# Value matmuls in two halves, a new expert stage, and 24 unread matmuls at the head of each causal iteration

## The chip, the cores and the metric

The kernel runs on one core of one Trainium2 chip. The metric is device time in microseconds (us) of one execution; lower is better. Three runs of the kernel before gave 2105.77, 2119.68 and 2094.37 us, median 2105.77.

## The reference

Everything is float32. The input x is 4 batch rows of 1024 tokens with 128 channels. Two blocks follow each other:

```python
x = x + layernorm(attn(layernorm(x)))        # causal, 16 heads of 8, rotary positions, projections with biases
h = layernorm(x)
# inside the second block:
hn  = layernorm(h) * ln1_g + ln1_b
y   = h + softmax(q k.T / sqrt(8)) v @ wo + bo          # 16 heads, NOT causal
hn2 = layernorm(y) * ln2_g + ln2_b
idx = argmax(hn2 @ gate_w + gate_b)                     # one of 8 experts for each token
mid = relu(hn2 @ w1[idx] + b1[idx])                     # 128 -> 512
moe = mid @ w2[idx] + b2[idx]                           # 512 -> 128
x = x + layernorm(y + moe)
```

## The kernel before

**The iterations.** The attention part is a row of ten `iteration(k, ...)` calls with a barrier of all engines behind each. Iteration 0 only prepares, 1 to 4 do the causal attention of the four batch rows, 5 to 8 the full attention, and 9 only finishes. Each also prepares the next row's q, k and v (`prep`) and finishes the row before (`post`).

**A step.** An iteration with attention goes through 4 groups of 4 heads (`G`, `HG`), each cut into steps of one half (512 queries) and one key tile `kt` of 128 keys: 12 steps a group where causal, 16 where full. So there are 4 x 48 causal steps and 4 x 64 full ones, 448 in all. In a diagonal step of a causal group only the columns from `off` (0, 128, 256 or 384) on are computed. TensorE walks a step so: for head j = 0 to 3 the score matmul into one of three banks `stb` (L648), then one part of an item of side work (`item(mine[j // 2], j % 2)`), and after j = 2 `weigh(n - 2)`, the value matmuls of the step before last (L624): four heads, each 128 keys x 9 columns against up to 512 columns of `PT`, into rows 32j to 32j + 8 of the one bank `OB`. A float32 matmul gives two records, so there are 8 for a call.

**The other engines in a step.** ScalarE takes `stb` and writes the exponentials to `PT` (L726, three steps deep); where a chunk (group and half) is complete it copies `OB` to `OT` in `close(n - 2)`, after its third exponential. It waits for `av_done`, which `weigh` raises. GpSimd masks the diagonal tile of `PT` (L878) and raises `masked`. Each engine takes its instructions in a written order; semaphores join them.

**The item "max".** The row maximum for the next group is computed ahead: one unit is 128 queries of one head against 1024 keys (full) or fewer (causal), in two matmuls of up to 512 keys (L552) into one of two `slot` tiles, and one reduction on VectorE (L773 full, L769 causal). A score matmul uses rows 0 to 63 of the array and a max matmul rows 64 to 127. `plan` spreads the units and the projections over the steps by a table of VectorE costs. A full group has 32 units for 16 steps, two a step. The last full iteration has none in its last group.

**Placement.** After the attention one block counts the tokens of each expert, and GpSimd scatters all 4096 token rows, sorted, to `sorted_scratch` in 32 indirect DMAs (L1071), while SyncE loads the experts' weights to `W` (L1008). The last eight of these loads are `b1`, 16 bytes for a partition each. `w2` is loaded as 2048 contiguous bytes for a partition.

**The expert stage.** 40 slots of 128 rows go through a software pipeline, ten buffers deep (`PER`), written as (stage, lag) lists for each engine. PE: transpose (`turn`, L1239), 512 hidden channels (`hidden`, L1250, 4 matmuls, 8 records), `back` (L1260, 8 records). ACT: copy and relu. VectorE: the expert's weights from `W` to `WS` (L1148), biases, statistics, norm, residual. GpSimd: for each slot an addition and a power on one column (L1190, L1193), and the scatter to the output (L1202). SyncE reloads the buffer `XS[u]` once the scatter `rows_out[u]` of ten slots before has landed (L1115). In `hidden` the weights of one matmul are 128 columns, each four elements from the next: `WS[...].rearrange("c (p f) -> c f p", f=NF)[:, f, :]`.

Of the kernel before, what the change touches and what calls it, by code (L numbers as in the profile page):

```python
# [33 lines left out]
PER = 10  # L34
DEPTH = 3
ROUNDS = SLOTS // PER
DIGITS = 5
# [157 lines left out]
def build_kernel(nc, x, consts, tables, biases, masks, w1, b1, w2, b2, key_rows, no_token, before, token_ids, out):  # L195
# [16 lines left out]
    with ExitStack() as whole:  # L212
# [8 lines left out]
        for name, width in CONST_PARTS:  # L221
# [19 lines left out]
        halfneg = sb("halfneg", [P, NT])  # L241
        epsilon = sb("epsilon", [P, 1])
        LG = sb("LG", [P, NT, E])
# [11 lines left out]
        s_tokens = [sem(f"s_tokens{b}") for b in range(B)]  # L255
        s_before, s_sorted, w_in, counted, placed = (
            sem(n) for n in ("s_before", "s_sorted", "w_in", "counted", "placed"))
        s_cleared = sem("s_cleared")
# [104 lines left out]
        def iteration(k, a=None, prep=None, prep_b=None, post=None, post_b=None, clear=False):  # L363
# [60 lines left out]
            with nc.Block() as block:  # L424
# [114 lines left out]
                def _(pe):  # L539
# [69 lines left out]

                    def weigh(n):  # L610

                        g, half, kt, off, diag, last_kt, chunk = steps[n]
                        pe.wait_ge(exp_done, HG * (n + 1))
                        if diag:

                            pe.wait_ge(masked, sum(x[4] for x in steps[:n + 1]))
                        if kt == 0 and chunk >= 1:

                            pe.wait_ge(o_evacuated, chunk)
                        if chunk == 2 * (G - 1) and kt == 0:  # L620

                            pe.wait_ge(vg_done, 1)
                        for j in range(HG):
                            last = nc.tensor.matmul(OB[32 * j:32 * j + D + 1, off:HALF], VG[g][:, kt, j, :],  # L624
                                                    PT[:, n % DEPTH, j, off:HALF], start=(kt == 0),
                                                    stop=(kt == last_kt), skip_group_check=True)
                        last.then_inc(av_done, 1)

                    steps = [step for step, _ in ticks if step is not None]
                    n = 0  # L630
                    for step, items in ticks:
# [12 lines left out]
                        for j in range(HG):  # L644
                            m = HG * n + j
                            if m >= 3:
                                pe.wait_ge(exp_done, m - 2)
                            nc.tensor.matmul(stb[:, m % 3, off:HALF], KALL[LOW:LOW + ROWS, g % 2, j, kt * P:(kt + 1) * P],  # L648
                                             QALL[LOW:LOW + ROWS, g % 2, half, j, off:HALF],
                                             start=True, stop=True).then_inc(st_full, 1)  # L650
                            if j // 2 < len(mine):
                                item(mine[j // 2], j % 2)
                            if j == 2 and n >= 2:
                                weigh(n - 2)
                        for it in mine[2:]:
                            item(it)
                        n += 1
                    if n:
                        weigh(n - 2)
                        weigh(n - 1)  # L660

                @block.scalar
                def _(act):
# [51 lines left out]
                    for step, items in ticks:  # L715
# [242 lines left out]
        for b in range(1, B - 1):  # L958
# [33 lines left out]
        w_loads = [(W[:, :, 0:F], w1.rearrange("e c f -> c e f"))]  # L992
        w_loads += [(W[:, e, F:2 * F].rearrange("p (f c) -> p f c", f=NF), w2[e].rearrange("(p f) c -> p f c", f=NF))
                    for e in range(E)]
        w_loads += [(W[:, :, 2 * F:2 * F + C], b2.unsqueeze(0).to_broadcast([P, E, C]))]
        w_loads += [(W[:, e, 2 * F + C:WIDE], b1[e].rearrange("(p f) -> p f", f=NF)) for e in range(E)]

        with nc.Block() as block:
            @block.sync
            def _(sp):  # L1000
                sp.dma_start(BF[:], before).then_inc(s_before, 16)
                sp.dma_start(IDS[:], token_ids).then_inc(s_before, 16)
                for b in range(B):
# [8 lines left out]
            def _(pe):  # L1012
                pe.wait_ge(s_before, 32)
                for n in range(2):
                    nc.tensor.matmul(pR[:, n, 0:B * NT * E], BF[:, n, :], OH[:].rearrange("p b te -> p (b te)"),
                                     start=True, stop=True).then_inc(counted, 1)

            @block.vector
# [56 lines left out]
        end_iteration()  # L1075

        slot_mem = ExitStack()
        XS = sb("XS", [P, PER, ROW], F32, slot_mem)
# [32 lines left out]
        with nc.Block() as block:  # L1111
# [16 lines left out]
            def _(dve):  # L1128
# [47 lines left out]
                def finish(i, u, first):  # L1176
# [4 lines left out]

                pipeline(dve, [(add, 3), (bias, 1), (stats, 3), (fetch, 0), (grouped_in, 3), (norm, 4),
                               (aggregate, 3), (finish, 4)], look_up)

            @block.gpsimd
            def _(pool):
                def inverse(i, u, first):

                    pool.wait_ge(measured, i * PER + u + 1)
                    nc.gpsimd.tensor_tensor(rstd[:, u:u + 1], mv[:, u, 1:2], epsilon[:], ALU.add)\  # L1190
                        .then_inc(eps_added, 1)
                    pool.wait_ge(eps_added, i * PER + u + 1)
                    nc.gpsimd.tensor_tensor(rstd[:, u:u + 1], rstd[:, u:u + 1], halfneg[:, 0:1], ALU.pow)\  # L1193
                        .then_inc(inverted, 1)

                def finished_in(i, u, first):

                    pool.wait_ge(finished, i * PER + u + 1)

                def send(i, u, first):  # L1200

                    nc.gpsimd.indirect_dma_start(  # L1202
                        out=out_rows, out_offset=bass.IndirectOffsetOnAxis(ap=XS[:, u, 3 * C:].bitcast(U32), axis=0),
                        in_=YS[:, u, :], in_offset=None, bounds_check=B * T - 1, oob_is_err=False)\
                        .then_inc(rows_out[u], 16)

                pipeline(pool, [(finished_in, 4), (inverse, 3), (send, 4)])

# [24 lines left out]
            def _(pe):  # L1233
# [7 lines left out]
                def hidden(i, u, first):  # L1241
# [83 lines left out]
```

## Time and profile before

| | |
|---|---|
| median of 3 runs | 2105.77 us |
| profiled execution, its own time | 2109.31 us |
| its span | 2107.6 us |
| mean granted TensorE clock | 0.805 |
| busy PE / DVE / ACT / POOL | 80% / 59% / 47% / 20% |

The span by part, between the barriers: iteration 0 to 91 us; causal iterations 91 to 287, 492, 696 and 909; full iterations 909 to 1147, 1402, 1658 and 1881; iteration 9 to 1921; placement to 1980; expert stage to the end. A granted clock of 1.00 is 2.4 GHz and one of 0.50 is 1.2 GHz.

### The profile page before, as it was taken

What the parts mean: (1) busy time and instruction counts of PE and PEld (TensorE: products, weight loads), DVE (VectorE), ACT (ScalarE), POOL (GpSimd) and SP (SyncE); (2) the same over time, 40 slices, a digit from 0 to 9 for tenths busy, and PEclk for the clock granted to TensorE, in tenths of its full rate; (3) what the DMA queues carried; (4) which work ended last, traced back from release to release, by engine and by line L of the source; (5) the groups of instructions that cost most, each with busy time, mean ns of one, the idle gap of its engine ahead of it and who ended that gap; (6) DMA issues with size and microseconds to landing.
All of it is one profiled execution on the core that took longest, in us unless ns stands there. A gap on an engine that the chain in (4) does not pass through costs nothing. (4 is left out here: it accounts for less than half of the span.)

```text
span 2107.6 us, 25489 instructions
## 1 busy us (share of the span) xinstructions
PE 1678.6 (80%) x8428; PEld 732.8 (35%) x8428; DVE 1236.7 (59%) x2490; ACT 995.2 (47%) x2142; POOL 421.5 (20%) x676
## 2 busy tenths in 40 slices
PE   2688888788888888878888888888888888862398
PEld 1333333333333333323223233222332333311398
DVE  6655555555555545676766666676667666603265
ACT  0145543454445444455666555665556665650143
POOL 3022113211321222112000121001110002003476
PEclk8577657675768576789999998997889998985699
DMA  3314232323222432242314232121322321116631
GB/s 108 69 33 115 65 83 65 94 66 84 76 84 55 104 91 61 51 94 77 136 49 140 67 101 60 45 66 46 101 61 51 69 60 35 29 49 177 223 89 54
DMA packets 64323, 167.69 MB, mean 80 GB/s; under 512 B 8085, under 2 KB 40088, under 8 KB 59816
## 3 DMA queue, kind: packets, MB, share of 16 engines
q1 hardware_dynamic: 60872, 157.70, 28.1%
q0 software_dynamic: 3328, 8.41, 1.1%
q8 instruction: 69, 1.13, 0.2%
q14 instruction: 54, 0.44, 0.1%
HBM read 113.64 MB, written 59.28 MB: 82 GB/s over the span
## 5 line engine op out<-in xcount | busy, mean ns | idle before, releaser
L726 ACT ACTIVATE PT<-stb 128x512 f32<-128x512 f32 (+3 forms) x1792 | 879.5, 553 | 814.2 <-PE stb L648 810.0
L552 PE MATMUL slot<-KALL,QALL 64*128 64x512 f32 (+3 forms) x1792 | 755.7, 499 | 209.0 <-DVE NM L773 87.2
L773 DVE TENSOR_REDUCE NM<-slot 128x1 f32<-128x1024 f32 x512 | 604.7, 1219 | 302.6 <-PE slot L552 302.2
L648 PE MATMUL stb<-QALL,KALL 64*128 64x512 f32 (+3 forms) x1792 | 736.7, 494 | 54.7 <-ACT PT L726 39.7
L769 DVE CUSTOM_DVE_ANT_0 JUNK<-slot,TRI 128x128 bf16<-128x128 f32 (+7 forms) x512 | 372.8, 755 | 315.5 <-PE slot L552 314.7
L648 PEld LDWEIGHTS stb<-QALL,KALL 64*128 64x128 f32 x1792 | 343.3, 221 | 615.4 <-ACT PT L726 389.1
L624 PE MATMUL OB<-PT,VG 128*9 128x512 f32 (+3 forms) x3584 | 517.2, 656 | 1.6 <-POOL PT L878 1.6
L552 PEld LDWEIGHTS slot<-KALL,QALL 64*128 64x128 f32 x1792 | 351.1, 223 | 397.1 <-issue 279.2
L878 POOL TENSOR_SCALAR_AFFINE_SELECT PT<-PT 128x512 f32<-128x512 f32 x128 | 81.5, 636 | 607.0 <-ACT PT L726 603.6
L870 POOL TENSOR_SCALAR NMP<-NM 128x16 bf16<-128x16 f32 x64 | 13.0, 203 | 696.3 <-DVE NM L773 646.7
L624 PEld LDWEIGHTS OB<-PT,VG 128*9 128x9 f32 x3584 | 54.8, 90 | 132.9 <-ACT PT L726 85.0
L1250 PE MATMUL pH<-XTS,WS 128*128 128x128 f32 x320 | 81.2, 399 | 0.0
L1250 PEld LDWEIGHTS pH<-XTS,WS 128*128 128x128 f32 x320 | 77.7, 327 | 0.2 <-ACT XTS L1216 0.2
L1225 ACT ACTIVATE MID<-pH,WS 128x128 f32<-128x128 f32 x160 | 45.6, 368 | 62.1 <-PE pH L1250 62.1
L579 PE MATMUL slot<-XT,CONST 128*128 128x512 f32 x96 | 58.5, 745 | 8.2 <-DVE NM L769 7.1
L1148 DVE COPY WS<-W 128x1156 f32 x40 | 29.8, 746 | 48.6 <-issue 48.6
L670 ACT COPY OT<-OB 128x512 f32<-128x512 f32 x64 | 37.5, 586 | 41.8 <-PE OB L624 41.0
L1239 PE MATMUL pX<-CONST,XS 128*128 128x128 f32 x40 | 11.5, 286 | 56.4 <-DMA XS<-sorted_scratch 56.4
L1202 POOL DMA_INDIRECT out_dram<-YS,XS x40 | 48.0, 1199 | 7.5 <-issue 7.5
L598 PE MATMUL slot<-CONST,NUM 128*128 128x128 f32 x128 | 23.0, 353 | 30.6 <-DVE NUM L786 17.5
L1216 ACT COPY XTS<-pX 128x128 f32<-128x128 f32 x40 | 11.2, 280 | 69.5 <-PE pX L1239 69.5
L1260 PE MATMUL pY<-WS,MID 128*128 128x128 f32 x320 | 42.4, 276 | 0.3 <-ACT MID L1225 0.3
(111 smaller groups left out, 832.2 us busy)
## 6 DMA issues: line engine op xcount, KB each, us to landing
KALL<-k_scratch SPq DMA_DIRECT2D x128, 256.0 KB
QALL<-q_scratch SPq DMA_DIRECT2D x128, 256.0 KB
heads_scratch<-OT SPq DMA_DIRECT2D x32, 512.0 KB, 11.8
q_scratch<-parts SPq DMA_DIRECT2D x32, 256.0 KB, 4.1
k_scratch<-kparts SPq DMA_DIRECT2D x8, 1024.0 KB, 12.3
sorted_scratch<-in_no_token SPq DMA_DIRECT2D x8, 962.5 KB
XS<-sorted_scratch SPq DMA_DIRECT2D x40, 192.5 KB, 2.4
NUM<-heads_scratch SPq DMA_DIRECT2D x8, 512.0 KB, 5.0
```

The lines of the kernel that those rows point to most:

```text
L552: last = nc.tensor.matmul(slot(it)[:, c:e], w, KALL[HIGH:HIGH + ROWS, g % 2, j, c:e], start=True, stop=True)
L579: last = nc.tensor.matmul(o[:, c:c + HALF], wgt[f"{name}{prep}"], XT[:, c:c + HALF], start=True, stop=True)
L624: last = nc.tensor.matmul(OB[32 * j:32 * j + D + 1, off:HALF], VG[g][:, kt, j, :], PT[:, n % DEPTH, j, off:HALF], start=(kt == 0), stop=(k ...
L648: nc.tensor.matmul(stb[:, m % 3, off:HALF], KALL[LOW:LOW + ROWS, g % 2, j, kt * P:(kt + 1) * P], QALL[LOW:LOW + ROWS, g % 2, half, j, off: ...
L726: nc.scalar.activation(PT[:, n % DEPTH, j, off:HALF], stb[:, m % 3, off:HALF], ACT.Exp, scale=SCALE).then_inc(exp_done, 1)
L769: emptied(nc.vector.tensor_tensor_reduce(out=JUNK[:, slot_of(it) % 2, 0:keys], in0=slot(it)[:, 0:keys], in1=TRI[:, T - keys:T], scale=-1.0 ...
L773: emptied(nc.vector.tensor_reduce(NM[:, half, at:at + 1], slot(it)[:, 0:keys], AX.X, ALU.max, negate=True), it)
L878: nc.gpsimd.affine_select(own, own, [[0, HG], [1, P]], ALU.is_ge, 0.0, base=0, channel_multiplier=-1).then_inc(masked, 1)
L1202: nc.gpsimd.indirect_dma_start(out=out_rows, out_offset=bass.IndirectOffsetOnAxis(ap=XS[:, u, 3 * C:].bitcast(U32), axis=0), in_=YS[:, u, ...
L1225: last = nc.scalar.activation(MID[:, u % 2, f * P:(f + 1) * P], pH[:, u % 2, f * P:(f + 1) * P], ACT.Relu, bias=WS[:, u % DEEP, at:at + 1])
L1250: last = nc.tensor.matmul(pH[:, u % 2, f * P:(f + 1) * P], w_f, XTS[:, u % 2, :], start=True, stop=True)
L1260: last = nc.tensor.matmul(pY[:, u % 2, 0:C], MID[:, u % 2, f * P:(f + 1) * P], WS[:, u % DEEP, F + f * C:F + (f + 1) * C], start=(f == 0), ...
```

## The change

Three independent edits.

*The value matmuls in two halves.* `weigh(n, part)` does columns 0 to 255 as part 0 and 256 to 511 as part 1. Part 0 of step n - 1 stands behind head 3 of step n, and part 1 of step n - 2 behind head 1; before, all of step n - 2 stood behind head 2. Part 0 carries the waits, part 1 raises `av_done`. ScalarE's `close` moves from behind its third exponential to behind its second. Where `off` is 256 or more, part 0 only waits.

*The 24 matmuls.* At the head of iterations 1 to 4 TensorE runs 24 bf16 matmuls, 128 x 128 against 256 columns, into `OB`, which nobody reads.

*The expert stage and its loads.* `w2` and `b1` are laid out so that hidden channel f * 128 + p lies on partition p. The weights of a `hidden` matmul are then 128 contiguous columns, `w2` comes in pieces of 512 bytes, and `b1` comes in one DMA of 32 rows, is transposed by TensorE and copied by ScalarE. GpSimd's addition and power are done for two slots at once, and so are the two scatters, one lag later (5 in place of 4).

```diff
+WARM = 24
...
-        epsilon = sb("epsilon", [P, 1])
+        epsilon = sb("epsilon", [P, 2])
...
-                    def weigh(n):
+                    def weigh(n, part):
...
+                        left, right = (off, HALF // 2) if part == 0 else (max(off, HALF // 2), HALF)
+                        if part == 0:
+                            pe.wait_ge(exp_done, HG * (n + 1))
...
+                        if left >= right:
+                            return
                         for j in range(HG):
-                            last = nc.tensor.matmul(OB[32 * j:32 * j + D + 1, off:HALF], VG[g][:, kt, j, :],
-                                                    PT[:, n % DEPTH, j, off:HALF], start=(kt == 0),
+                            last = nc.tensor.matmul(OB[32 * j:32 * j + D + 1, left:right], VG[g][:, kt, j, :],
+                                                    PT[:, n % DEPTH, j, left:right], start=(kt == 0 and part == 0),
                                                     stop=(kt == last_kt), skip_group_check=True)
-                        last.then_inc(av_done, 1)
+                        if part:
+                            last.then_inc(av_done, 1)
...
+                    for _ in range(WARM if a == 1 else 0):
+                        nc.tensor.matmul(OB[:, 0:2 * P], idb[:], MASKS[:].rearrange("p a b -> p (a b)"), start=True,
+                                         stop=True)
...
-                            if j == 2 and n >= 2:
-                                weigh(n - 2)
+                            if j == 1 and n >= 2:
+                                weigh(n - 2, 1)
+                            if j == 3 and n >= 1:
+                                weigh(n - 1, 0)
...
+                            if j == 1 and n >= 2:
+                                close(n - 2)
                             if j == 2:
-                                if n >= 2:
-                                    close(n - 2)
                                 empty_slots(items)
...
-        w_loads += [(W[:, e, F:2 * F].rearrange("p (f c) -> p f c", f=NF), w2[e].rearrange("(p f) c -> p f c", f=NF))
+        w_loads += [(W[:, e, F:2 * F].rearrange("p (f c) -> p f c", f=NF), w2[e].rearrange("(f p) c -> p f c", f=NF))
...
-        w_loads += [(W[:, e, 2 * F + C:WIDE], b1[e].rearrange("(p f) -> p f", f=NF)) for e in range(E)]
...
+                sp.dma_start(B1T[:], b1.rearrange("e (f p) -> (e f) p", p=P)).then_inc(b1_in, 16)
...
+                pe.wait_ge(b1_in, 16)
+                nc.tensor.transpose(pB[:, 0:E * NF], B1T[:], idf[0:E * NF, 0:E * NF]).then_inc(b1_turned, 1)
...
+                act.wait_ge(b1_turned, 1)
+                nc.scalar.copy(W[:, :, 2 * F + C:WIDE], pB[:, 0:E * NF].rearrange("p (e f) -> p e f", f=NF))\
+                    .then_inc(b1_set, 1)
...
-                pipeline(dve, [(add, 3), (bias, 1), (stats, 3), (fetch, 0), (grouped_in, 3), (norm, 4),
-                               (aggregate, 3), (finish, 4)], look_up)
+                pipeline(dve, [(add, 3), (bias, 1), (stats, 3), (fetch, 0), (grouped_in, 3), (norm, 5),
+                               (aggregate, 3), (finish, 5)], look_up)
...
+                    if u % 2 == 0:
+                        return
+                    pair = slice(u - 1, u + 1)
                     pool.wait_ge(measured, i * PER + u + 1)
...
+                    nc.gpsimd.tensor_tensor(rstd[:, pair], mv[:, pair, 1], epsilon[:], ALU.add).then_inc(eps_added, 2)
...
-                pipeline(pool, [(finished_in, 4), (inverse, 3), (send, 4)])
+                pipeline(pool, [(finished_in, 5), (inverse, 3), (send, 5)])
...
-                        w_f = WS[:, u % DEEP, 0:F].rearrange("c (p f) -> c f p", f=NF)[:, f, :]
+                        w_f = WS[:, u % DEEP, f * P:(f + 1) * P]
```

## Rows read from the trace of the kernel before

**Rows 1.** The page's slices: granted TensorE clock in 40 equal slices, tenths.
```profile
PEclk8577657675768576789999998997889998985699
```
**Rows 2.** Busy time by stretch: length, engines' busy us (records), clock, DMA share, GB/s.
```profile
91.00:287.00 196.00, 168.42 (x816) 68.87 (x816) 104.47 (x285) 90.75 (x209) 41.60 (x76) 0.69 0.26 66
...
696.00:909.00 213.00, 176.64 (x840) 73.69 (x840) 124.78 (x299) 93.36 (x211) 45.53 (x80) 0.70 0.30 76
909.00:1147.00 238.00, 199.43 (x1080) 71.41 (x1080) 166.97 (x203) 143.05 (x275) 25.42 (x48) 0.96 0.34 101
...
1658.00:1881.00 223.00, 193.64 (x1007) 68.51 (x1007) 122.35 (x150) 140.21 (x272) 16.61 (x31) 0.92 0.19 47
...
1980.00:2108.00 128.00, 115.85 (x680) 115.00 (x680) 79.33 (x280) 52.14 (x200) 78.39 (x120) 0.95 0.27 79
```
**Rows 3.** Timeline, one step of full iteration 5: start, length, engine, instruction, [idle before].
```profile
1065.09 0.50 PE L648 MATMUL stb<-QALL,KALL 64*128 64x512 f32 x1
...
1065.43 0.40 PE L648 MATMUL stb<-QALL,KALL 64*128 64x512 f32 x1
...
1065.63 2.07 ACT L726 ACTIVATE PT<-stb 128x512 f32<-128x512 f32 x4 [1.25 <-PE stb L648]
1065.66 2.36 DVE L773 TENSOR_REDUCE NM<-slot 128x1 f32<-128x1024 f32 x2 [0.96 <-PE slot L552]
...
1067.03 0.47 PE L552 MATMUL slot<-KALL,QALL 64*128 64x512 f32 x1 [0.26 <-DVE NM L773]
...
1067.43 1.05 PE L624 MATMUL OB<-PT,VG 128*9 128x512 f32 x8
...
1068.40 0.50 PE L648 MATMUL stb<-QALL,KALL 64*128 64x512 f32 x1
```
**Rows 4.** Timeline: half-wide value matmuls at full clock; an exponential without max units.
```profile
347.44 0.62 PE L624 MATMUL OB<-PT,VG 128*9 128x256 f32 x8
...
1875.47 2.06 ACT L726 ACTIVATE PT<-stb 128x512 f32<-128x512 f32 x4 [0.53 <-PE stb L648]
```
**Rows 5.** Timeline, head of causal iteration 1: first scores, value matmuls of two widths.
```profile
90.94 0.76 PE L648 MATMUL stb<-QALL,KALL 64*128 64x512 f32 x1 [3.44 <-PEq L297]
...
101.44 1.89 PE L624 MATMUL OB<-PT,VG 128*9 128x512 f32 x8
...
108.22 1.04 PE L624 MATMUL OB<-PT,VG 128*9 128x256 f32 x8
```
**Rows 6.** Busy time by stretch, the same place; columns as in Rows 2.
```profile
105.00:112.00 7.00, 7.00 (x39) 2.89 (x39) 3.47 (x11) 3.93 (x9) 3.42 (x7) 0.50 0.52 112
```
**Rows 7.** Chain that ended last, one expert slot: start, length, step.
```profile
2008.45 1.86 PE pH L1250 x8
2010.31 0.89 PE pY L1260 x8
2011.20 0.11 PE pX L1239
```
**Rows 8.** Groups by line on GpSimd: busy us, mean ns, idle before.
```profile
L1202 POOL DMA_INDIRECT out_dram<-YS,XS x40 | 48.0, 1199 | 7.5 <-issue 7.5
...
L930 POOL TENSOR_TENSOR rstd<-rstd,halfneg 128x8 f32<-128x8 f32 x20 | 33.4, 1672 | 1.7
...
L1193 POOL TENSOR_TENSOR rstd<-rstd,halfneg 128x1 f32<-128x1 f32 x40 | 23.7, 593 | 3.1
```
**Rows 9.** DMA issues of the expert stage: KB each, median us to landing.
```profile
XS<-sorted_scratch SPq DMA_DIRECT2D x40, 192.5 KB, 2.4
...
out_dram<-YS,XS POOLq DMA_INDIRECT x40, 2.6
```
**Rows 10.** Timeline of the placement: weight loads, last scatter, first load of the expert stage.
```profile
1957.36 13.71 SPq L1008 DMA_DIRECT2D W<-in_b  x9
...
1971.34 0.96 POOL L1071 DMA_INDIRECT sorted_scratch<-TOK,spoti  x1 [0.30 <-issue]
...
1979.88 4.12 SPq L1115 DMA_DIRECT2D XS<-sorted_scratch  x9
```

More of the change, by code:

```diff
@@ L255, in build_kernel @@
         s_tokens = [sem(f"s_tokens{b}") for b in range(B)]
-        s_before, s_sorted, w_in, counted, placed = (
-            sem(n) for n in ("s_before", "s_sorted", "w_in", "counted", "placed"))
+        s_before, s_sorted, w_in, counted, placed, b1_in, b1_turned, b1_set = (
+            sem(n) for n in ("s_before", "s_sorted", "w_in", "counted", "placed", "b1_in", "b1_turned", "b1_set"))
         s_cleared = sem("s_cleared")
@@ L608, in item @@
                             {"turn": do_turn, "side": do_side}[it[0]](it)
-                    def weigh(n):
+                    def weigh(n, part):
                         g, half, kt, off, diag, last_kt, chunk = steps[n]
[L613 to L622, printed above, removed]
+                        left, right = (off, HALF // 2) if part == 0 else (max(off, HALF // 2), HALF)
+                        if part == 0:
+                            pe.wait_ge(exp_done, HG * (n + 1))
+                            if diag:
+                                pe.wait_ge(masked, sum(x[4] for x in steps[:n + 1]))
+                            if kt == 0 and chunk >= 1:
+                                pe.wait_ge(o_evacuated, chunk)
+                            if chunk == 2 * (G - 1) and kt == 0:
+                                pe.wait_ge(vg_done, 1)
+                        if left >= right:
+                            return
                         for j in range(HG):
-                            last = nc.tensor.matmul(OB[32 * j:32 * j + D + 1, off:HALF], VG[g][:, kt, j, :],
-                                                    PT[:, n % DEPTH, j, off:HALF], start=(kt == 0),
+                            last = nc.tensor.matmul(OB[32 * j:32 * j + D + 1, left:right], VG[g][:, kt, j, :],
+                                                    PT[:, n % DEPTH, j, left:right], start=(kt == 0 and part == 0),
                                                     stop=(kt == last_kt), skip_group_check=True)
-                        last.then_inc(av_done, 1)
+                        if part:
+                            last.then_inc(av_done, 1)
                     steps = [step for step, _ in ticks if step is not None]
+                    for _ in range(WARM if a == 1 else 0):
+                        nc.tensor.matmul(OB[:, 0:2 * P], idb[:], MASKS[:].rearrange("p a b -> p (a b)"), start=True,
+                                         stop=True)
                     n = 0
@@ L658, in _ @@
                     if n:
-                        weigh(n - 2)
-                        weigh(n - 1)
+                        weigh(n - 2, 1)
+                        weigh(n - 1, 0)
+                        weigh(n - 1, 1)
                 @block.scalar
@@ L1016, in _ @@
                                      start=True, stop=True).then_inc(counted, 1)
+                pe.wait_ge(b1_in, 16)
+                nc.tensor.transpose(pB[:, 0:E * NF], B1T[:], idf[0:E * NF, 0:E * NF]).then_inc(b1_turned, 1)
+            @block.scalar
+            def _(act):
+                act.wait_ge(b1_turned, 1)
+                nc.scalar.copy(W[:, :, 2 * F + C:WIDE], pB[:, 0:E * NF].rearrange("p (e f) -> p e f", f=NF))\
+                    .then_inc(b1_set, 1)
             @block.vector
@@ L1075, in build_kernel @@
         end_iteration()
+        turned_once.close()
         slot_mem = ExitStack()
@@ L1187, in inverse @@
                 def inverse(i, u, first):
+                    if u % 2 == 0:
+                        return
+                    pair = slice(u - 1, u + 1)
                     pool.wait_ge(measured, i * PER + u + 1)
-                    nc.gpsimd.tensor_tensor(rstd[:, u:u + 1], mv[:, u, 1:2], epsilon[:], ALU.add)\
-                        .then_inc(eps_added, 1)
+                    nc.gpsimd.tensor_tensor(rstd[:, pair], mv[:, pair, 1], epsilon[:], ALU.add).then_inc(eps_added, 2)
                     pool.wait_ge(eps_added, i * PER + u + 1)
-                    nc.gpsimd.tensor_tensor(rstd[:, u:u + 1], rstd[:, u:u + 1], halfneg[:, 0:1], ALU.pow)\
-                        .then_inc(inverted, 1)
+                    nc.gpsimd.tensor_tensor(rstd[:, pair], rstd[:, pair], halfneg[:, 0:2], ALU.pow)\
+                        .then_inc(inverted, 2)
                 def finished_in(i, u, first):
-                    pool.wait_ge(finished, i * PER + u + 1)
+                    if u % 2:
+                        pool.wait_ge(finished, i * PER + u + 1)
                 def send(i, u, first):
[L1202 to L1205, printed above, removed]
-                pipeline(pool, [(finished_in, 4), (inverse, 3), (send, 4)])
+                    for v in (u - 1, u) if u % 2 else ():
+                        nc.gpsimd.indirect_dma_start(
+                            out=out_rows, out_offset=bass.IndirectOffsetOnAxis(ap=XS[:, v, 3 * C:].bitcast(U32), axis=0),
+                            in_=YS[:, v, :], in_offset=None, bounds_check=B * T - 1, oob_is_err=False)\
+                            .then_inc(rows_out[v], 16)
+                pipeline(pool, [(finished_in, 5), (inverse, 3), (send, 5)])
             @block.scalar
```

3 lines of the change are left out of this document (added).

## The prediction

> **What bounds the kernel now.** I read the granted clock in slices first [rows 1]: 5 to 8 tenths through the causal iterations, 9 to 10 through the full ones. Then the busy time by iteration [rows 2]: TensorE is busy for 168.4 of 196 us in a causal iteration and for 199.4 of 238 us in a full one; VectorE, ScalarE and GpSimd are far from full. TensorE sets the pace, but it is not simply full: in a full step ScalarE waits 1.25 us and VectorE 0.96 us for it [rows 3].
>
> The timeline of that step shows why. Its period is 2.36 + 0.96 = 3.32 us. The first matmul of the second max unit starts at 1067.03, as soon as VectorE has given a slot back. The value matmuls start 0.40 us later and hold TensorE for 0.97 us, to 1068.40. Only then does the unit's second matmul run, and VectorE has been out of work since 1068.02. The loop is reduction 1.18, wake-up 0.18, first matmul 0.40, value matmuls 0.97, second matmul with its latency 0.57: 3.30 us. So what binds a full step is a block of value matmuls inside a two-slot exchange, not the work of any engine.
>
> **The halves, full iterations.** The new order puts heads 0 and 1 with both matmuls of unit one, then half the value matmuls, then heads 2 and 3 with both matmuls of unit two, then the other half. Nothing stands inside a unit any longer. A score and a max matmul run side by side, so each half of the step costs TensorE a pair (0.34, 1065.09 to 1065.43), the last pair up to the value matmuls (0.40), and a half-wide block: 0.62 us as recorded against 1.05 for the full width, and as the full one holds the engine 0.08 less than recorded, 0.54 [rows 3, 4]. Twice 1.28 is 2.56 us. VectorE needs 2.36, ScalarE 2.07. So TensorE binds at 2.56, and 0.76 us a step goes. The steps with two max units are 4 x 64 - 16 = 240: 182 us at most.
>
> Not all of it comes. 64 steps of 3.32 are 212 us, and the iterations take 238 to 256 [rows 2]: the rest lies in steps with projections, norms and late loads, which wait for other things. And two waits move nearer. ScalarE now copies `OB` behind its second exponential, and part 0 of the new chunk's first step waits for that copy behind head 3 of the same step, where it had a whole step before; by the periods above it is late by about 0.3 us, at 32 chunks 10 us. What stands behind it on TensorE is the next step's scores, and ScalarE for them. The last group's 16 steps without max units have only ScalarE's wait of 0.53 us to give [rows 4]; a second entry into the value matmuls costs most of that, I count nothing. Of 182 I take two thirds, **-120 us**; bounds -40 (the wait moves elsewhere in half of the steps and side work eats more) and -175.
>
> **A rule against it.** Going from scores to value matmuls takes 0.40 us where the next pair follows in 0.34 or less, so an entry costs some 0.06 to 0.16 us and each step now has two [rows 3]. The Trainium skill, TensorEngine Tiling (Array Packing), Key Properties, says that changing the tiling mode, unlike changing the tile, drains TensorE; a split that doubles the changes goes against that rule. By the rule alone the sum would be a loss; the trace agrees that there is a drain, and shows a wait several times its size.
>
> **The halves, causal iterations.** At half clock the engine is full: 7.00 of 7 us busy at 0.50 [rows 6]. There a split costs 2 x 1.04 - 1.89 = 0.19 us in the matmuls [rows 5] and up to 0.16 for the entry. Of 12 steps 8 are split (`off` below 256), 128 in all: +45 us at most. At full clock the gain of the full steps is to be had. With a mean clock of 0.69 to 0.70 [rows 2], 38% of the time is at full clock, some 73 of 192 steps, times 0.76: -55 us. In a diagonal step part 0 now waits for GpSimd's mask half a step earlier; the mask of 0.64 us follows the exponentials at once unless a norm or a split of maxima stands before it in GpSimd's order. I take **-10 us**, between -55 and +45.
>
> **The 24 matmuls.** TensorE starts its first score at once, having waited for nothing but the barrier [rows 5]. So nothing hides them: ScalarE waits for the scores, VectorE for the max matmuls, and behind these the whole iteration. 24 x 256 columns, a column a cycle at 1.2 GHz, are 5.1 us (my estimate; the score rate of 512 columns in 0.34 us at full clock, with its weight load, would give 8.2 at half clock; at 2.4 GHz throughout it is 2.6). Four times: +20 us. Against it, the clock is 0.50 at the head of the iteration though the engine is busy throughout [rows 5, 6], and dense matmuls over the whole array may raise it. Value matmuls at half clock take 1.89 for 1.05 us, but scores wait on others too, so I let work at full clock go 1.25 times as fast; 15 us of it in each iteration buys 3 us, 12 in all. Net **+8 us**, between -15 and +30.
>
> **The expert stage.** A slot costs 1.86 + 0.89 + 0.11 = 2.86 us on TensorE, and that chain is unbroken [rows 7]. `hidden` and `back` stream the same 8 records of 128 columns; what differs is that the weights of `hidden` are strided. Contiguous, they should take 0.89 us: 1.89 a slot. Now others bind. VectorE needs 79.3 / 40 = 1.98 us [rows 2]. GpSimd for a pair: addition 0.17, power between 0.59 (one column) and 1.67 (eight), some 0.75 for two, two scatters of 1.2 to 1.3, gaps 0.6: 4.2 us, 2.1 a slot [rows 8]; unpaired it would be 2.3. And a ring: with lag 5 and pairs the even slot's row leaves about seven slots and 1.1 us after its transpose, lands 2.6 us later, its buffer is reloaded in 2.4 and the issue takes 0.3 [rows 9]; 7p + 6.4 must fit into 10p, so p is at least 2.13. I take 2.2: 40 x 0.66 = **-26 us**; bounds p 2.5 (-14) and 1.98 (-35).
>
> **Placement.** The eight `b1` loads go; with `b2` they held the queue for 13.7 us. But the last scatter starts at 1971.34 whatever is loaded, one each 1.26 us, and the stage ends with its landing, 8.5 us before the first load of the next [rows 10]. A lighter queue may shorten the landing, four times as many pieces for `w2` may lengthen it: **-2 us**, between -5 and +4. The transpose and the copy of `b1` lie beside the scatters.
>
> **Sum.** -120 - 10 + 8 - 26 - 2 = -150 on the profiled execution's own 2109.3: 1959. That execution stands 3.5 us above the median of the runs; I predict **1957 us**.
>
> **Rivals.**
> - *The block was not the limit.* Once it is split, the slot exchange waits at another place (part 0 for the exponentials and the copy of `OB`, unit two for its slot), and only 0.25 us a step is won: 240 x 0.25 = 60 for 120, 2020 us. For it: causal steps and side work make up more than half of the time. Against: both waits of [rows 3] end at the same block. Chance 0.2.
> - *The clock comes up and stays.* The 24 matmuls, or simply denser work, keep the causal iterations at full clock as the full ones are. 62% of 818 us, 507 us, at 1.25 times the pace is 100 us less: 1860 us. The Trainium skill, TensorE: Matmul & The Clock Gate, Part 1, has the throttle released by sustained activity, and by that the warm-up should do it. Here the trace does not agree: 7.00 us of 7 busy at 0.50 [rows 6]. Chance 0.12.
> - *Slower: TensorE was full after all.* The price of a second entry and two weight loads, 0.3 us a step in 256 full steps (+77), 0.35 in 128 causal ones (+45), +20 for the 24 matmuls, -28 for the rest: 2223 us. It decides once the idle time of TensorE in a full step, 0.26 us ahead of the unit, and what the unpaired matmuls cost are less than the price; [rows 3] say that it is not. Chance 0.05.
> - *The expert stage keeps 2.86 us*, since the strided weights were not the cause: 26 us back, 1983; inside the range.
>
> **Chances and range.** Forecast 0.6 (its own range 1905 to 2010), the first rival 0.2, the clock 0.12, slower 0.05, no change 0.03. The range of 8 in 10 is 1893 to 2043. A change under 1% (21 us) is what a measurement of this kernel can hardly tell from none. Faster by over 1%: 0.92; within: 0.03; slower: 0.05.
>
> **What would show it.** In full iterations the steps with two units: 2.5 to 2.7 us from one score of head 0 to the next, VectorE's wait under 0.2 us, value groups of 8 records twice as many at 0.62 us. ScalarE's copy followed by a value matmul that waits for it. In causal iterations a head of 5 us with idle ScalarE, and the clock of the slices after it. `hidden` at 0.89 us, the slot at 2.1 to 2.3 us, with the reload or GpSimd as the releaser. Wrong if the full steps stay above 3 us, or if the causal iterations change by over 15 us each.

## The result and the profile after

| | before | after |
|---|---|---|
| median of 4 runs (range), us | 2112.7 (2094.4 to 2120.8) | 1873.0 (1859.6 to 1877.8) |
| profiled execution's span | 2107.6 | 1857.8 |
| iteration 0 | 90.8 | 89.4 |
| causal iterations 1 to 4 | 818.4 | 739.0 |
| full iterations 5 to 8 | 972.1 | 818.8 |
| iteration 9 | 40.1 | 40.0 |
| placement | 58.4 | 59.6 |
| expert stage | 127.8 | 111.0 |

The ratio is 0.8866 [0.8786, 0.8946]: 11% faster, more than predicted (1957, range 1893 to 2043). The stages are read between their barriers in the two profiles. Of 249.8 us the full iterations give 153.3 (predicted 120), the causal ones 79.4 (predicted 2, with the 24 matmuls), the expert stage 16.8 (predicted 26). The profiled execution of after lies 13.5 us under its median. Four other kernels with the same attention code, further down, have a causal part of 740 to 750, and eight others with the same code in the full iterations 819 to 826 there, so the stage gains above are at the favourable end by up to 11 us (causal) and 7 us (full).

The page's slices, the granted clock after:

```profile
PEclk8578787767787768788999799997989999975698
```

Against [rows 1] more slices of the causal iterations are at 7 and 8 where 5 to 7 stood. The busy time by stretch, columns as in [rows 2]: the first and last causal iteration, the first and last full one, the expert stage.

```profile
89.00:262.00 173.00, 156.05 (x1096) 67.60 (x1096) 105.20 (x285) 91.99 (x209) 41.68 (x76) 0.79 0.30 75
641.00:828.00 187.00, 165.99 (x1120) 71.53 (x1120) 124.55 (x299) 94.71 (x211) 45.59 (x80) 0.80 0.34 87
828.00:1032.00 204.00, 189.61 (x1592) 70.68 (x1592) 168.02 (x203) 148.55 (x275) 25.52 (x48) 0.95 0.38 111
1465.00:1647.00 182.00, 173.16 (x1519) 64.10 (x1519) 122.69 (x150) 145.62 (x272) 16.66 (x31) 0.99 0.23 58
1747.00:1858.00 111.00, 84.69 (x680) 79.75 (x680) 78.25 (x280) 53.63 (x200) 69.05 (x80) 0.92 0.32 91
```

TensorE's records rose by half in a full iteration, its busy time fell from 199.4 to 189.6 us, and the idle rest from 38.6 to 14.4.

A full step after, timeline of iteration 5 (columns as in [rows 3]):

```profile
995.74 4.72 ACT L739 ACTIVATE PT<-stb 128x512 f32<-128x512 f32 x8 [0.34 <-PE stb L658]
...
996.42 0.49 PE L658 MATMUL stb<-QALL,KALL 64*128 64x512 f32 x1
...
996.75 0.39 PE L658 MATMUL stb<-QALL,KALL 64*128 64x512 f32 x1
...
997.08 0.62 PE L630 MATMUL OB<-PT,VG 128*9 128x256 f32 x8
...
997.63 0.49 PE L658 MATMUL stb<-QALL,KALL 64*128 64x512 f32 x1
...
998.29 0.62 PE L630 MATMUL OB<-PT,VG 128*9 128x256 f32 x8
...
998.84 0.50 PE L658 MATMUL stb<-QALL,KALL 64*128 64x512 f32 x1
```

Half a step is 0.33 + 0.33 + 0.55 = 1.21 us and a step 2.42, where it was 3.32. The waits of 1.25 and 0.96 us in each step [rows 3] are gone: ScalarE waits 0.34 us once and then runs eight exponentials, two steps, without a gap, and VectorE's own timeline has 15 reductions without one.

```profile
994.93 18.07 DVE L786 TENSOR_REDUCE NM<-slot 128x1 f32<-128x1024 f32 x15
```

So two engines are now full at once, TensorE and VectorE, in the window of that one step:

```profile
996.42:998.84 2.42, 2.42 (x29) 0.83 (x25) 2.42 (x3) 2.17 (x5) 0.00 (x0) 1.00 0.49 102
```

The head of causal iteration 1, timeline:

```profile
89.53 4.51 PE L638 MATMUL OB<-MASKS,idb 128*128 128x256 bf16 x24 [3.44 <-PEq L298]
...
93.97 0.50 PE L658 MATMUL stb<-QALL,KALL 64*128 64x512 f32 x1
...
94.51 2.06 ACT L739 ACTIVATE PT<-stb 128x512 f32<-128x512 f32 x4 [22.75 <-PE stb L658]
```

ScalarE's first exponential starts 5.0 us behind the barrier, where before it was 0.8 us.

### The profile page after: what moved, and what is told of

The parts are those of the page before. It is cut to its first block and busy times, and to the rows that moved or that the text cites. A ratio compares the mean times of both kernels' runs of the same rounds, so it can differ in the third digit from the quotient of the medians.

```text
span 1857.8 us, 31791 instructions
## 1 busy us (share of the span) xinstructions
PE 1557.1 (84%) x11597; PEld 687.8 (37%) x11597; DVE 1242.5 (67%) x2490; ACT 1024.3 (55%) x2143; POOL 412.7 (22%) x636
## 5 line engine op out<-in xcount | busy, mean ns | idle before, releaser
L739 ACT ACTIVATE PT<-stb 128x512 f32<-128x512 f32 (+3 forms) x1792 | 913.6, 550 | 576.4 <-PE stb L658 532.6
L553 PE MATMUL slot<-KALL,QALL 64*128 64x512 f32 (+3 forms) x1792 | 695.3, 473 | 108.5 <-DVE NM L782 41.9
L630 PE MATMUL OB<-PT,VG 128*9 128x256 f32 (+1 forms) x6656 | 557.8, 412 | 8.7 <-ACT OT L683 4.0
L658 PEld LDWEIGHTS stb<-QALL,KALL 64*128 64x128 f32 x1792 | 321.1, 208 | 369.6 <-ACT PT L739 297.4
L553 PEld LDWEIGHTS slot<-KALL,QALL 64*128 64x128 f32 x1792 | 319.9, 214 | 258.8 <-issue 157.9
L630 PEld LDWEIGHTS OB<-PT,VG 128*9 128x9 f32 x6656 | 101.7, 89 | 303.8 <-issue 226.4
L1173 DVE COPY WS<-W 128x1156 f32 x40 | 29.9, 748 | 49.9 <-issue 49.8
L1279 PE MATMUL pH<-XTS,WS 128*128 128x128 f32 x320 | 45.3, 286 | 2.2 <-ACT XTS L1245 1.7
L698 ACT CAST NMT<-slot 48x128 f32<-48x128 bf16 x64 | 16.1, 252 | 54.4 <-PE slot L564 54.4
L1231 POOL DMA_INDIRECT out_dram<-YS,XS x40 | 44.1, 1101 | 8.8 <-issue 8.5
L942 POOL TENSOR_SCALAR rstd<-mv 128x8 f32<-128x8 f32 x20 | 5.0, 249 | 183.5 <-DVE mv L819 183.1
```

The lines of the kernel that those rows point to most:

```text
L553: last = nc.tensor.matmul(slot(it)[:, c:e], w, KALL[HIGH:HIGH + ROWS, g % 2, j, c:e], start=True, stop=True)
L630: last = nc.tensor.matmul(OB[32 * j:32 * j + D + 1, left:right], VG[g][:, kt, j, :], PT[:, n % DEPTH, j, left:right], start=(kt == 0 and p ...
L1231: nc.gpsimd.indirect_dma_start(out=out_rows, out_offset=bass.IndirectOffsetOnAxis(ap=XS[:, v, 3 * C:].bitcast(U32), axis=0), in_=YS[:, v, ...
```

## The experiments

All runs are kernels of one core, each timed beside the kernel before. Stage times are between barriers of one profiled execution each; "causal" is the sum of iterations 1 to 4, "full" that of 5 to 8. How far one profile can be trusted shows where kernels share their code in a stage: causal as in after 739.0 to 749.8 (five kernels), full as in after 818.8 to 826.0 (nine), expert stage as in after 110.3 to 112.1 and once 115.9 (eight).

| kernel | causal | full | expert | median | ratio [95%] |
|---|---|---|---|---|---|
| whole_j2 | 828.1 | 972.0 | 110.5 | 2106.4 | 0.9983 [0.9956, 1.0011] |
| split_j2 | 821.9 | 972.0 | 111.2 | 2099.4 | 0.9945 [0.989, 1.0] |
| whole_j1 | 794.1 | 867.5 | 112.1 | 1952.0 | 0.9225 [0.9164, 0.9286] |
| nowarm | 732.9 | 823.2 | 111.7 | 1866.1 | 0.8831 [0.8764, 0.8898] |
| fill2 | 766.3 | 822.6 | 115.9 | 1897.7 | 0.9028 [0.8967, 0.9089] |
| fill6 | 795.0 | 825.4 | 111.9 | 1921.8 | 0.9122 [0.9081, 0.9164] |
| whole_fill6 | 857.6 | 969.9 | 110.3 | 2132.0 | 1.0116 [1.0061, 1.0171] |
| unpaired | 749.8 | 820.4 | 122.0 | 1882.4 | 0.8959 [0.8894, 0.9024] |
| ring20 | 746.7 | 826.0 | 108.9 | 1870.5 | 0.8862 [0.881, 0.8915] |
| acthalf | 747.0 | 825.7 | 106.5 | 1869.0 | 0.8867 [0.881, 0.8924] |
| acthalf_unpaired | 740.2 | 825.7 | 112.4 | 1870.6 | 0.8877 [0.8811, 0.8942] |
| acthalf_ring20 | 726.6 | 818.8 | 99.0 | 1851.8 | 0.8799 [0.8745, 0.8854] |

**Place and width of the value matmuls.** Each of three kernels is the changed one with another order in `keys`; the cuts of code here and below are shortened. In the two kernels with j == 2, ScalarE's copy of `OB` also goes back behind its third exponential; what that move alone is worth was not tested.

```
# whole_j2: the order of before
-    if j == 1 and n >= 2: weigh(n - 2, 1)
-    if j == 3 and n >= 1: weigh(n - 1, 0)
+    if j == 2 and n >= 2: weigh(n - 2, None)   # full width
# whole_j1: the same with j == 1
# split_j2: weigh(n - 2, 0); weigh(n - 2, 1), both at j == 2
```

> The changed kernel with the value matmuls whole again and behind head 2, as before; the 24 matmuls and the new expert stage stay. Theory A (halves and their places made the gain in both kinds of iteration): full iterations back to 970 us in all, causal ones to 810 to 835: 2085 to 2100 us. Theory B (the 24 matmuls made the causal gain): full 970, causal about 740: 2015 us. Step of a full iteration 3.3 us in both.

> The changed kernel with the value matmuls whole, but behind head 1, between the two max units and not inside one. Theory 1, what cost the time was that the block stood inside a unit of the two-slot exchange: the step needs 2.36 to 2.5 us (two pairs 0.67, block with its entry 1.3, two pairs 0.5), full iterations 820 us or less, total 1860 to 1890 us. Theory 2, what cost the time was the length of the block, 0.97 us, wherever it stands, as it starves ScalarE and VectorE: a step of 2.9 us and more, total above 1940 us.

> The changed kernel with the value matmuls in halves, but both halves one behind the other at head 2 of the step after next, inside the second max unit: the split without its new places. Both theories: no gain from the split, full steps of 3.3 to 3.5 us, total 2085 to 2130 us. Against the kernel with whole value matmuls at this place it gives the price of the split alone: by my prediction 0.12 us a full step at full clock and 0.19 at half clock, 30 to 50 us over the kernel.

whole_j2 keeps the 24 matmuls and the new expert stage and is no faster than before (2106 us, just above the 2085 to 2100 that theory A gave it): the whole gain of the attention is in the split and its places. split_j2 has as many instructions as the change and gains nothing in full iterations, and the price of 30 to 50 us that I had expected of the split does not show either: its median is 7 us under that of whole_j2, with intervals that overlap. whole_j1 moves the block out of the second max unit at full width and gives 104.5 of the 153 us there; halves give 49 more. By the medians of all runs the place is worth 154 us and the halves 79, both kinds of iteration together; the profiled execution of whole_j1 lies 12.4 us above its median. Its step, matmuls of a full iteration:

```profile
1054.63 0.49 PE L659 MATMUL stb<-QALL,KALL 64*128 64x512 f32 x1
...
1056.24 1.05 PE L631 MATMUL OB<-PT,VG 128*9 128x512 f32 x8
1057.21 0.49 PE L659 MATMUL stb<-QALL,KALL 64*128 64x512 f32 x1
```

Period 2.58 us, 0.16 over the halves' 2.42. So the block's place is the larger part. But neither theory had whole_j1: I gave a step of 2.36 to 2.5 us and at most 1890 us if only the place counted, 2.9 us and over 1940 if only the length did, and it has a step near the first and a total of 1952. Place and length both count: in the next step ScalarE still waits 0.52 us for a score, while VectorE waits only 0.24. In split_j2 two half blocks in a row take 0.98 us, as one whole one:

```profile
1091.57 1.05 PE L630 MATMUL OB<-PT,VG 128*9 128x256 f32 x16
...
1092.55 0.50 PE L658 MATMUL stb<-QALL,KALL 64*128 64x512 f32 x1
```

**The causal iterations: less time or more clock?** A time multiplied by its mean granted clock is what it would be at full clock, if everything in it scaled, the waits for other engines too. It is an estimate. The sums are by iteration, each clock read to two digits, so a sum is good to some 4 us:

| | time | clock | at full clock | TensorE idle |
|---|---|---|---|---|
| before | 818.4 | 0.695 | 569 | 129 |
| whole_j2 | 828.1 | 0.715 | 592 | 134 |
| whole_j1 | 794.1 | 0.742 | 589 | 136 |
| after | 739.0 | 0.769 | 569 | 78 |
| nowarm | 732.9 | 0.752 | 551 | 77 |
| fill2 | 766.3 | 0.802 | 614 | 59 |
| fill6 | 795.0 | 0.892 | 709 | 57 |
| whole_fill6 | 857.6 | 0.882 | 757 | 124 |

From whole_j2 to after 89 us go. At whole_j2's clock, 569 would take 795: by this reckoning 33 us are shorter work and waits, and 56 us are the clock, 0.715 to 0.769. Where the idle time doesn't scale, the clock's part is smaller: read directly, TensorE's idle time falls by 56 us and its busy time by 33. No run separates the two further. By place alone (whole_j1) neither the reckoned work changes (592 to 589) nor the idle time (134 to 136), and yet 34 us go and the clock is at 0.742. Five kernels with the attention code of after have 0.750 to 0.769, so a step of 0.027 is only just above what chance does; what raised it, if it rose, no run shows.

Two kernels add matmuls to each causal step, fill2 and fill6, and a third, whole_fill6, does it in the old order. `zeros` is a 128x128 bf16 tile of zeros, so that the matmuls add nothing to `OB`; in whole_fill6 they stand behind a wait for ScalarE's copy of `OB`, where a chunk begins.

```
     if j == 3 and n >= 1:
         weigh(n - 1, 0)
+        for _ in range(6 if a == 1 else 0):          # fill2: 2
+            nc.tensor.matmul(OB[:, 0:2 * P], zeros[:], MASKS[:]..., start=False, stop=True)
# whole_fill6: whole_j2, and six of them at j == 1
```

> The changed kernel with two more matmuls in each causal step, behind part 0 of the value matmuls: bf16 zeros, 128 x 128, against 256 columns, added to OB, which they leave as it is. Reckoned at full clock (time x granted clock) the four causal iterations need 569 us in the changed kernel and 592 with whole value matmuls, but they take 739 and 828: of 89 us gained 33 are work and waiting, the rest is the clock, 0.769 against 0.715. Theory C, the clock follows how densely TensorE works, so the halves bought it by closing gaps: with the filling (192 x 0.21 = 40 us more at full clock) the clock goes to 0.85 and above, the causal iterations take 680 to 720 us, total 1815 to 1855. Theory D, the clock went up for another reason (the narrower matmuls, chance): clock at 0.77 as before and the causal iterations longer by 40 to 80 us, total 1915 to 1955.

> The same with six such matmuls a causal step. Theory C: 123 us more work at full clock, 691 in all, clock 0.95 and above, causal iterations 700 to 730 us, total 1835 to 1865. Theory D: clock as before, 120 to 240 us longer, total 1990 and above.

> The kernel with whole value matmuls at their old place (whole_j2: causal iterations 828 us, clock 0.715, 592 us reckoned at full clock), with six matmuls of zeros in each causal step, behind head 1. Theory C, the clock follows the density of TensorE's work whatever the order: clock 0.85 or above in the causal iterations, reckoned at full clock some 715 us, so 810 to 850 us although 123 us of work were added, total 2090 to 2130. Theory D, it was the halves or their order that raised the clock: clock 0.72 as before, causal iterations 950 us and more, total above 2220.

All causal iterations in one stretch, columns as in [rows 2], of the kernel before:

```profile
91.00:909.00 818.00, 689.08 (x3320) 288.85 (x3320) 450.89 (x1206) 365.55 (x838) 183.72 (x316) 0.70 0.29 74
```

Of after:

```profile
89.00:828.00 739.00, 660.80 (x4440) 289.65 (x4440) 454.18 (x1206) 371.91 (x838) 183.88 (x316) 0.77 0.32 82
```

Of fill6:

```profile
90.00:885.00 795.00, 737.76 (x5568) 363.50 (x5568) 454.37 (x1206) 366.32 (x838) 184.04 (x316) 0.89 0.30 77
```

Of whole_fill6:

```profile
90.00:948.00 858.00, 733.98 (x4522) 346.33 (x4523) 450.24 (x1206) 377.62 (x838) 184.08 (x317) 0.88 0.28 71
```

Added matmuls raise the clock, in either order: 0.77 to 0.80 and 0.89, and 0.72 to 0.88. The clock so moves the way of theory C, less far in fill2 and fill6 than it said (0.85 and 0.95), and the times go the other way: fill6 costs 141 us of work at full clock by the table and gets 0.12 of clock for it, 56 us slower in all. fill2 costs 45 and is 27 slower. whole_fill6 does 165 more and loses only 30. The clock gives back a part of the price of a filler, with six of them most of it, never all. The Trainium skill, TensorE: Matmul & The Clock Gate, Part 1, has sustained activity release the throttle; by that rule the fillers should raise the clock, and the traces agree, 0.77 to 0.89. The fillers are also of another kind than the matmuls around them, bf16 and over the whole array; whether density or kind counts, these runs do not separate. What paid in these runs was closing gaps with work that was due anyway.

**The 24 matmuls.** `WARM = 24` becomes 0.

> The changed kernel (1873 us in its runs) without the 24 matmuls at the head of each causal iteration. The causal iterations got 79 us shorter where I had predicted 2. Theory A, the halves did that as in the full iterations: the four causal iterations lose the 4.5 us in which the 24 matmuls held TensorE (18 us in all) and give back what a higher clock at the head was worth (up to 15): 1865 to 1880 us, each causal iteration within 5 us of its length in the changed kernel. Theory B, the 24 matmuls did it by the clock: the causal iterations go back to 200 us and more each, 1940 us or above.

In after they take 4.51 us in iteration 1 (estimate 5.1), 4.10 in iteration 3 and 2.78 in 2 and 4, where the clock is still up from the iteration before (estimate 2.6 at full clock). The clock of the 18 us behind them is higher: 0.72, 0.65, 0.65 and 0.66 in the four iterations, where nowarm has 0.50, 0.55, 0.62 and 0.53 behind its first score and before 0.50 each time. Iteration 1 of after, columns as in [rows 2]:

```profile
89.00:94.00 5.00, 4.47 (x26) 3.19 (x26) 0.00 (x0) 0.00 (x0) 0.00 (x0) 0.59 0.35 105
94.00:112.00 18.00, 16.19 (x98) 7.54 (x97) 12.01 (x55) 9.59 (x24) 5.67 (x11) 0.72 0.30 67
```

The causal iterations are 726.6 and 732.9 us in the two kernels without them (acthalf_ring20 and this one) and 739.0 to 749.8 in the five with them. So they cost 6 to 23 us by single profiles, and the higher clock behind them doesn't pay for them. The intervals of the runs overlap (0.8831 and 0.8866), so the medians alone would not tell. Theory A of nowarm holds, theory B (1940 us or above) is out.

**The expert stage.** Five kernels, the last two combinations. unpaired takes the pipelines of VectorE and GpSimd of before (one addition, power and scatter a slot, lag 4) and keeps contiguous weights and new loads.

```
# ring20: 20 slots a round, so 20 buffers in the ring
-PER = 10
+PER = 20
# acthalf: ScalarE copies the first F columns of a slot's weights
-    nc.vector.tensor_copy(WS[:, u % DEEP, :], W[:, expert, :])
+    nc.vector.tensor_copy(WS[:, u % DEEP, F:], W[:, expert, F:])
+    nc.scalar.copy(WS[:, u % DEEP, 0:F], W[:, expert, 0:F])
# acthalf_unpaired: both; acthalf_ring20: acthalf, PER = 20, WARM = 0
```

> The changed kernel with GpSimd's part of the expert stage as before: one slot at a time, lag 4; the contiguous weights and the new loads stay. In the changed kernel a slot takes 2.45 us (111.0 us with 13 us of head and tail) where I had predicted 2.2, and TensorE waits for the reload of XS. Theory A, the ring of ten buffers binds because pairs and lag 5 send a row off two slots later: unpaired the ring has two slots more, GpSimd binds at 2.3 us a slot (0.18 + 0.57 + 1.3 and gaps), the stage takes 105 to 108 us, 3 to 6 us less than in the changed kernel. Theory B, pairing pays as I had it (GpSimd at 2.33 before, 2.1 after): the stage takes 112 us or more.

> The changed kernel with twenty buffers in the expert stage in place of ten (PER 20, two rounds), so that no reload is waited for. Theory A, the reload of XS is what keeps a slot at 2.45 us: now 2.0 to 2.15 us, the stage 94 to 100 us. Theory B, GpSimd's pairs or VectorE keep it there: the stage stays at 108 us or more and the wait of the transposes for the loads is gone all the same.

> The changed kernel with the copy of an expert's weights to WS shared: ScalarE copies the 512 columns of w1, VectorE the other 644. In the traces so far GpSimd's addition took 0.18 us where it ran alone and 0.83 in the unpaired kernel, where it began 0.04 us before VectorE's 0.75 us copy and ended with it; its power took 1.25 us for 0.72 beside the copy with 20 buffers. Theory E, GpSimd is held while VectorE copies, so the pair costs it 4.6 us and not 4.2: with a copy of 0.42 us the stage (111.0 us in the changed kernel) takes 102 to 107 us. Theory F, GpSimd's own work or the ring keeps the stage: 109 to 113 us, or more if ScalarE's 0.5 us a slot is felt.

> The same in the unpaired kernel, whose stage took 122.0 us. Theory E: GpSimd is held 0.33 us less for each slot, 2.73 goes to 2.4: 107 to 111 us. Theory F: 120 us or more.

> The same with 20 buffers, and without the 24 matmuls: what the runs so far point to as the best. With 20 buffers alone the stage took 108.9 us. Theory E: 97 to 103 us, total 1850 to 1865 us. Theory F: 107 us or more in the stage, total above 1860.

The chain of waits of after, one slot in the middle of the stage (start, length, step):

```profile
1780.10 3.75 DMA out_dram<-YS,XS
...
1784.01 2.51 DMA XS<-sorted_scratch
...
1786.56 0.33 PE pX L1268
...
1786.90 0.90 PE pH L1279 x8
...
1787.79 0.91 PE pY L1289 x8
```

`hidden` takes 0.90 us for the 1.86 of [rows 7]: the strided weights were its cause. Here the chain runs through the ring, scatter, reload, transpose, and the transposes wait 9.1 us within the stage for such loads. With 20 buffers that wait is gone, and yet the stage is only 2.1 us shorter (111.0 to 108.9), little more than the 1.8 by which seven of the eight kernels with one code differ; ring20 has two rounds in place of four, so fewer borders between rounds, where VectorE looks up the experts, and what that gives is not known. The rest is in GpSimd's groups (busy us, mean ns), after:

```profile
L1220 POOL TENSOR_TENSOR rstd<-rstd,halfneg 128x2 f32<-128x2 f32 x20 | 21.6, 1078 | 3.2 <-POOL rstd L1218 0.7
L1218 POOL TENSOR_TENSOR rstd<-mv,epsilon 128x2 f32<-128x2 f32 x20 | 4.5, 225 | 35.2 <-DVE mv L1192 21.2 <-DVE YS L1204 13.7
```

acthalf, whose copy on VectorE is shorter:

```profile
L1221 POOL TENSOR_TENSOR rstd<-rstd,halfneg 128x2 f32<-128x2 f32 x20 | 16.2, 808 | 3.2 <-POOL rstd L1219 0.7
```

and unpaired:

```profile
L1218 POOL TENSOR_TENSOR rstd<-rstd,halfneg 128x1 f32<-128x1 f32 x40 | 27.6, 691 | 3.1
L1215 POOL TENSOR_TENSOR rstd<-mv,epsilon 128x1 f32<-128x1 f32 x40 | 22.9, 573 | 23.9 <-DVE mv L1192 18.0 <-DVE YS L1204 4.8
```

An addition of one column took 0.18 us before; here it takes 573 ns in the mean, and a slot of unpaired's timeline shows why:

```profile
1821.12 0.83 POOL L1215 TENSOR_TENSOR rstd<-mv,epsilon 128x1 f32<-128x1 f32 x1
1821.16 0.75 DVE L1173 COPY WS<-W 128x1156 f32 x1
1822.02 0.57 POOL L1218 TENSOR_TENSOR rstd<-rstd,halfneg 128x1 f32<-128x1 f32 x1
1822.70 0.35 DVE L1184 TENSOR_SCALAR YS<-YS,mv,rstd 128x128 f32<-128x128 f32 x1 [0.80 <-POOL rstd L1218]
```

The addition ends when VectorE's copy of the weights has ended, 0.04 us after. Over the stage, 24 of the 40 additions lie beside such a copy and take 0.80 us in the mean, the other 16 take 0.23; in the kernel before none of the 40 lay beside one. The Trainium skill, SBUF — State Buffer, "Who interferes with whom", has a VectorE copy in a 2-port mode contend with GpSimd: the one that issues first has the shared port pair for its whole instruction, and the other blocks. No run shows the mode of this copy. The trace agrees on the length, 0.83 beside a copy of 0.75, and not on the order, since the addition's record begins 0.04 us before the copy's. Pairing pays 11.0 us (122.0 to 111.0), of which 5.9 are left once the copy is shorter (acthalf_unpaired to acthalf, 112.4 to 106.5). So a part of it goes with the copy, as fewer small operations can be caught. Another part is that a power for two is cheaper than two powers even where no copy runs beside it, 0.72 us (3 of 20 in after) against twice 0.57 (31 of 40 in unpaired). My theory A of unpaired, a shorter ring and 105 to 108 us, is out. acthalf gives 4.5 us, as theory E had it, and in acthalf_unpaired 9.6 of unpaired's 11.0 come back without any pairing (112.4 us, just above theory E's 111). With both, ring and copy, the stage takes 99.0: each alone gave 2.1 and 4.5, together 12.0, which fits two limits that cover each other. acthalf_ring20 is also the fastest kernel, 1851.8 us, 0.8799 [0.8745, 0.8854], against 0.8866 [0.8786, 0.8946] for the change; theory E gave it 97 to 103 us and 1850 to 1865. The two intervals overlap, so the total alone does not set them apart; the stage time does.

## Why the prediction was wrong

**The step that failed** is the one on the halves in causal iterations: "At half clock the engine is full: 7.00 of 7 us busy at 0.50". It took -10 us for them; measured, whole_j2 to after, it is -89, beyond my bound of -55, and before to after the causal iterations lost 23, 15, 15 and 26 us, where I had named over 15 each as a sign of being wrong. The step failed twice. First, 7 us at the head of one iteration stood for all half-clock time. By the clock of the trace the four causal iterations of before stand at 0.50 for 497 us, and TensorE is busy for 0.896 of it; in after it is 342 us and 0.945. Three stretches of 4 us of before in a row:

```profile
315.00:319.00 4.00, 3.62 (x15) 0.84 (x12) 0.73 (x1) 2.59 (x4) 0.00 (x0) 0.50 0.48 96
319.00:323.00 4.00, 3.63 (x10) 1.79 (x10) 3.67 (x9) 1.30 (x3) 0.00 (x0) 0.50 0.33 70
323.00:327.00 4.00, 3.47 (x14) 0.84 (x13) 1.28 (x5) 1.41 (x3) 0.00 (x0) 0.50 0.53 134
```

There was a gap to close at half clock too: from whole_j2 to after TensorE's idle time fell from 134 to 78 us, of it from 48 to 19 at half clock. Second, I held the clock constant. It went from 0.715 to 0.769 with the split and its places, and that is worth up to 56 of the 89 us by the estimate above. That the closed gaps raised it is argued and not shown: the fillers show that added matmuls do, and whole_j1 has a higher clock without less idle time. I had the clock as a rival ("the clock comes up and stays", 0.12) and named the 24 matmuls or denser work; the second was partly true, and the clock stayed at 0.77, not near full. That its 1860 us lie close to the measured 1873 is luck: it took all of its difference to the forecast from the clock, and of the measured 84 us some 33 come from the full iterations.

**Full iterations: mechanism right, size too small.** The step went to 2.42 us, not 2.56: the entry into the value matmuls costs no more than the distance of a pair (0.33, where I had put 0.40). The rule against the split, that of the Trainium skill, TensorEngine Tiling (Array Packing), Key Properties, has no visible price in this trace. 240 x 0.90 = 216 us at most; I took two thirds and 71% came. The two split about as +24 from the step and +9 from the share. VectorE has no gap in such a step either, so 2.42 is no longer TensorE's alone, as I had it for 2.56. ScalarE's copy of `OB` does hold value matmuls, 4.0 us over all and not 10; one such wait is the predicted 0.29 us:

```profile
1012.00 0.38 PE L630 MATMUL OB<-PT,VG 128*9 128x256 f32 x1 [0.29 <-ACT OT L683]
```

The first rival (the block not the limit, 0.25 us a step, 2020 us) falls with the 0.90 us that a step lost and with whole_j1, where moving the block alone gave most of it; the slower one (2223 us) falls with the 0.33 us of an entry and with split_j2, where twice as many weight loads cost nothing.

**The 24 matmuls**: +8 net, measured between +6 and +23. Right within what single profiles tell.

**Expert stage: -16.8 for -26.** `hidden` as predicted; the slot 2.45 for 2.2 us, near the bound of 2.5. I put the pair's power at 0.75 us and it took 1.08: 0.72 where no copy ran beside it, 1.14 in the 17 of 20 where one did, and the ring bound with it. The terms that I gave for a pair add up to 3.9 to 4.1 us, not 4.2, and the forecast from -150 on the median to 1956, not 1957; neither slip matters. **Placement** +1.2 for -2, within the bounds: the last scatter starts 49.8 us into the part as before, but lands after 6.0 us where it took 4.8, and the last weight load lands 0.3 us behind it. The gain that I gave the lighter queue did not come.

## What to carry to other kernels

Where two engines swap two buffers, look whether another block of work stands between the two halves of a unit: here moving it was worth 104 us of 972 in the full iterations, splitting it 49 more. Judge half-clock time over all of it, not by one window, and look at the clock and at TensorE's idle time beside the time: here the closed gaps came with a higher clock, while filler work cost more than the clock returned. Time small GpSimd operations where a large VectorE copy runs beside them, not alone.

## What the hardware showed unexpectedly

- The 8 records of `hidden` (128 columns each, f32) take TensorE 1.86 us with weights read at a stride and 0.90 us with contiguous ones.
- Splitting a block of 8 matmuls of 512 columns into 16 of 256, back to back, costs nothing at full clock (0.98 us against 0.97), though each needs its own weight load.
- The clock in the causal iterations went from 0.72 to 0.77 with the same 24 matmuls ahead (whole_j2 to after), from 0.70 to 0.75 without any (before to nowarm), by the split and its places alone, and to 0.89 with six more bf16 matmuls a step, while VectorE was busy for 450 to 455 us in all of them.
- GpSimd's addition of one column: 0.18 us before, 0.83 beside a VectorE copy of 0.75. Its power: 0.57 us for one column and 0.72 for two where no copy runs beside it.
